# The qkv weights as third transfer of SyncE's queue, and a new order of steps on TensorE, ScalarE and VectorE

**Trace summary.** How to read it: one execution, slowest core, us unless ns; L and a number is a source line. 1 busy time by engine, 2 the same in 40 slices (tenths; PEclk the granted TensorE clock), 3 DMA queues, 4 the chain that set the end, 5 groups by cost and what they waited for, 6 DMA issues and landing times.

```text
span 169.3 us, 2854 instructions; the slowest of 8 cores (168.0 to 169.3 us)
## 1 busy us (share of the span) xinstructions
PE 162.0 (96%) x1020; PEld 118.7 (70%) x1020; DVE 142.6 (84%) x242; ACT 139.6 (82%) x154; POOL 16.4 (10%) x31
## 2 busy tenths in 40 slices
PE   6789999799999999999999999999999999999993
PEld 6568868465567866576785765847865588899993
DVE  1759999999989996999999849699899859997614
ACT  3347699999999999899998998999979995699500
POOL 4365400452000000000000000000000000000000
PEclk9959999999999999999999999999999999999999
DMA  5793370000008500000000024000006000000002
GB/s 153 196 328 133 110 136 4 0 0 0 6 0 269 226 0 0 6 0 0 0 0 0 4 68 180 4 0 2 0 4 248 0 0 0 4 2 4 0 0 62
DMA packets 5293, 9.09 MB, mean 54 GB/s; under 512 B 416, under 2 KB 3232, under 8 KB 4768
## 3 DMA queue, kind: packets, MB, share of 16 engines
q1 hardware_dynamic: 5136, 8.72, 16.6%
q10 hardware_dynamic: 144, 0.20, 0.3%
HBM read 8.65 MB, written 0.26 MB: 53 GB/s over the span
## 4 chain that ended last, share of the span: by engine, by line
PE 80%; DVE 10%; DMA 7%; issue 1%; ACT 0%; DVEq 0%
PE ring L271 16%; PE ring L273 15%; PE ring L272 15%; PE pvb L372 9%; PE ring L450 6%; DMA work<-wq_t 5%; PE ring L358 3%; PE bank L391 2%; PE bank L404 2%; PE pvb L450 2%; PE bank L392 2%; PE bank L393 2%; DMA x<-x_own 2%; DVE xn_other L652 2%; PE bank L298 1%; DVE stats L637 1%
## 5 line engine op out<-in xcount | busy, mean ns | idle before, releaser
L549 ACT ACTIVATE E<-ring 128x1024 f32<-128x1024 f32 x56 | 55.8, 1031 | 5.6 <-PE ring L273 4.4
L736 DVE SCALAR_TENSOR_TENSOR acc<-E,acc 128x1024 f32<-128x1024 f32 x48 | 58.0, 1220 | 2.6 <-ACT E L549 2.0
L271 PE MATMUL ring<-phi_h,xT_h 128*128 128x512 f32 x112 | 45.7, 408 | 0.0
L273 PE MATMUL ring<-phi_h,xT_l 128*128 128x512 f32 x112 | 43.8, 391 | 0.0
L272 PE MATMUL ring<-phi_l,xT_h 128*128 128x512 f32 x112 | 43.7, 390 | 0.0
L542 ACT ACTIVATE probs<-ring 128x1024 f32<-128x1024 f32 x32 | 31.3, 1030 | 2.5 <-PE ring L358 2.1
L271 PEld LDWEIGHTS ring<-phi_h,xT_h 128*128 128x128 f32 x112 | 21.0, 188 | 8.4 <-issue 3.2
L273 PEld LDWEIGHTS ring<-phi_h,xT_l 128*128 128x128 f32 x112 | 21.0, 188 | 4.7
L272 PEld LDWEIGHTS ring<-phi_l,xT_h 128*128 128x128 f32 x112 | 21.1, 188 | 3.7
L372 PE MATMUL pvb<-probs,V 128*32 128x512 f32 x128 | 16.6, 602 | 0.0
L450 PE MATMUL ring<-y,LT 128*128 128x129 f32 x96 | 13.2, 275 | 0.0
(11 more groups left out here) (125 smaller groups left out, 221.0 us busy)
## 6 DMA issues: line engine op xcount, KB each, us to landing
W_sb<-W SPq DMA_DIRECT2D x4, 1024.0 KB, 6.3
W_sb<-x_rest SPq DMA_DIRECT2D x7, 256.0 KB, 8.8
acc<-phi SPq DMA_DIRECT2D x4, 256.0 KB, 6.0
y<-b SPq DMA_DIRECT2D x4, 256.0 KB, 6.6
x<-x_own SPq DMA_DIRECT2D x1, 256.0 KB, 3.0
out<-x SPq DMA_DIRECT2D x4, 64.0 KB, 1.6
work<-wq_t ACTq DMA_DIRECT2D x1, 192.0 KB, 8.5
wp<-wp_t SPq DMA_DIRECT2D x1, 64.0 KB, 8.2
```

The lines of the kernel that those rows point to most:

```text
L271: nc.tensor.matmul(dst, st_h, mv_h, start=True, stop=False)
L273: return nc.tensor.matmul(dst, st_l, mv_h, start=False, stop=True)
L549: nc.scalar.activation(E[:, d % E_RING, :], src, ACT.Exp).then_inc(ring_read, 1)
L736: nc.vector.scalar_tensor_tensor(out=dst, in0=E[:, d % E_RING, :], scalar=MOST, in1=dst, op0=ALU.min, op1=ALU.add).then_inc(sum_out, 1)
```

**Old kernel.**

| what | value |
|---|---|
| time, median of 2 runs | 171.91 us |
| the profiled execution: its own time | 171.14 us |
| its span on the slowest core | 169.3 us |
| spans of the 8 cores | 168.0 to 169.3 us |
| TensorE (matmuls) busy | 162.0 us, 96% |
| VectorE busy | 142.6 us, 84% |
| ScalarE busy | 139.6 us, 82% |
| GpSimd busy | 16.4 us, 10% |
| chain that ended last, by engine | TensorE 80%, VectorE 10%, DMA 7% |
| qkv weights in that chain | DMA 5% |
| qkv weights, 192 KB, issue to landing | 8.5 us |

**Task.**

```python
def reference(x, w_qkv, w_proj, phi, W, b):
    xn = layernorm(x)                                   # (8, 512, 128)
    # attention, per batch and head
    q, k, v = heads(xn @ w_qkv.T)                       # 16 heads of 8
    q, k = q * rsqrt(mean(q*q) + 1.19e-7), k * rsqrt(mean(k*k) + 1.19e-7)
    y = softmax(q @ k.T * 8 ** -0.5) @ v
    Vn = v / max(norm(v), 1e-12)
    y = y - sum(y * Vn) * Vn
    attn = merge(y) @ w_proj.T
    # soft experts
    logits = einsum('bmd,dnp->bmnp', xn, phi)           # 64 experts x 32 slots
    dispatch = softmax(logits, axis=0)                  # over the 8 batches
    combine = softmax(logits over all (n, p))
    slots = einsum('bmd,bmnp->bnpd', xn, dispatch)
    out = einsum('bnpd,bmnp->bmd', einsum('bnpd,nde->bnpe', slots, W) + b, combine)
    return x + attn + out
```

**Change tried.** The transfer of the qkv weights leaves ScalarE, together with ScalarE's wait for the own tokens ahead of it. It is now issued by SyncE, third after the own tokens and the first part of phi, and the transfers of phi parts 1 and up and of the other batches come behind it. The lists of steps of TensorE, ScalarE and VectorE have a new order. No step is added or taken away. On TensorE `qkv0` to `qkv3` now stand ahead of `L0`, and `stackT0` stands ahead of `L7` and `D0`. On VectorE `wq` stands ahead of `xT0` and `rmsA` still follows `stats3`. GpSimd's list is the same.

```diff
--- before.py
+++ after.py
@@ -70,28 +70,28 @@
 
 
 PE_TEXT = """
-    xT0 L0 L1 qkv0 qkv1 qkv2 qkv3 L2 xT1 L3 L4 L5 L6 D0 stackT0 stackT1 L7 stackT2 D1 xT2 A0 A1 xT3 stackT3 A2
-    D2 D3 D4 pv0 A3 A4 xT4 D5 pv1 A5 A6 xT5 D6 D7 pv2 A7 A8 xT6 D8 D9 A9 A10 pv3 xT7 D10 D11 D12 D13 D14 D15 A11
-    D16 D17 pv4 D18 Y0 D19 D20 pv5 A12 A13 D21 D22 D23 D24 pv6 D25 D26 D27 A14 A15 slots0 D28 D29 D30 D31 pv7
-    A16 A17 D32 D33 D34 D35 A18 A19 y0 pv8 A20 A21 Y1 D36 D37 A22 A23 pv9 D38 D39 D40 maxT D41 D42 pv10 pv11 A24
-    A25 maxB D43 A26 A27 slots1 D44 D45 D46 y1 pv12 A28 A29 D47 pv13 A30 A31 Y2 D48 D49 pv14 pv15 D50 D51 D52 Y3
-    D53 slots2 D54 D55 y2 C0 C1 AOT C2 proj C3 slots3 C4 y3 C5 C6 C7
+    xT0 qkv0 qkv1 qkv2 qkv3 L0 L1 L2 L3 L4 L5 xT1 L6 stackT0 L7 stackT1 xT2 D0 stackT2 D1 stackT3 A0 A1 xT3 D2 D3 A2
+    D4 A3 D5 A4 xT4 pv0 pv1 A5 A6 xT5 D6 D7 xT6 pv2 A7 A8 D8 D9 A9 pv3 A10 A11 xT7 D10 D11 D12 D13 D14 A12 A13 pv4 D15
+    D16 D17 D18 D19 pv5 pv6 A14 D20 Y0 D21 D22 D23 slots0 A15 A16 D24 D25 D26 D27 D28 pv7 y0 A17 D29 D30 D31 D32 D33
+    Y1 A18 A19 pv8 A20 D34 D35 D36 maxT A21 A22 pv9 A23 D37 D38 D39 D40 maxB pv10 pv11 A24 A25 D41 D42 D43 D44 A26 A27
+    slots1 D45 D46 D47 D48 D49 A28 A29 pv12 y1 pv13 A30 A31 Y2 D50 pv14 pv15 D51 D52 D53 D54 Y3 D55 slots2 C0 y2 C1 C2
+    AOT C3 slots3 C4 y3 C5 proj C6 C7
 """
 ACT_TEXT = """
-    phi0 phi1 xT0 phi2 L0 phi3 qkv0 qkv1 qkv2 qkv3 L1 L2 xT1 rmsS L3 L4 L5 values L6 D0 stackT0 stackT1 L7
-    stackT2 xT2 D1 A0 xT3 A1 A2 stackT3 D2 D3 D4 A3 xT4 A4 D5 A5 A6 xT5 D6 D7 A7 A8 D8 xT6 D9 A9 xT7 A10 own yT0
-    D10 D11 D12 squares D13 D14 D15 A11 D16 disp0 D17 D18 D19 D20 A12 A13 D21 D22 disp1 D23 D24 D25 D26 D27 A14
-    A15 disp2 D28 D29 D30 D31 A16 A17 D32 yT1 D33 D34 D35 A18 A19 A20 A21 D36 D37 A22 A23 D38 D39 disp3 D40 D41
-    D42 A24 A25 yT2 D43 A26 A27 disp4 D44 D45 D46 A28 A29 D47 A30 A31 disp5 D48 D49 yT3 D50 D51 comb0 D52 D53
-    D54 D55 comb1 disp6 disp7 comb2 comb3
+    phi0 xT0 phi1 qkv0 qkv1 qkv2 phi2 qkv3 L0 L1 phi3 rmsS L2 L3 values L4 L5 xT1 L6 stackT0 L7 stackT1 xT2 D0 stackT2
+    D1 A0 xT3 A1 D2 D3 A2 D4 stackT3 A3 xT4 D5 A4 A5 xT5 A6 D6 D7 xT6 A7 A8 D8 D9 A9 A10 xT7 A11 own D10 D11 D12 D13
+    yT0 D14 A12 A13 D15 D16 disp0 D17 D18 D19 A14 D20 disp1 D21 D22 D23 A15 A16 D24 D25 disp2 D26 D27 D28 yT1 A17 D29
+    squares D30 D31 D32 D33 A18 A19 A20 D34 D35 D36 A21 A22 A23 D37 disp3 D38 D39 D40 A24 A25 D41 D42 yT2 D43 D44 A26
+    A27 disp4 D45 D46 D47 D48 D49 A28 A29 A30 A31 D50 disp5 D51 D52 yT3 D53 D54 comb0 D55 comb1 disp6 disp7 comb2
+    comb3
 """
 DVE_TEXT = """
-    stats0 phi0 norm0 phi1 xT0 stats1 wq stats2 norm1 diff1 stats3 rmsA xT1 rmsB rmsC split0 split1 norm2 diff2
-    norm3 diff3 stats4 xT2 stats5 norm4 xT3 stats6 diff4 D0 norm5 D1 diff5 stats7 xT4 norm6 D2 diff6 D3 xT5 D4
-    D5 norm7 diff7 xT6 D6 D7 xT7 D8 D9 D10 D11 D12 D13 D14 max1 D15 max2 D16 D17 D18 D19 D20 max3 own D21 vnorm
-    Y0 low0 low1 D22 D23 D24 max4 D25 max5 D26 D27 D28 max6 D29 D30 D31 D32 slots0 low2 y0 Y1 D33 D34 max7 D35
-    D36 D37 maxT D38 D39 low3 D40 maxB sub0 D41 D42 D43 slots1 sub1 D44 low4 y1 D45 D46 sub2 D47 low5 Y2 D48 D49
-    Y3 D50 fin slots2 D51 D52 y2 D53 D54 D55 AOT low6 proj low7 sub3 slots3 y3 out
+    stats0 phi0 norm0 wq xT0 stats1 phi1 stats2 stats3 rmsA norm1 rmsB diff1 rmsC split0 norm2 xT1 diff2 split1 norm3
+    xT2 D0 diff3 stats4 stats5 D1 xT3 norm4 stats6 norm5 diff4 diff5 D2 xT4 stats7 norm6 diff6 xT5 D3 D4 norm7 D5
+    diff7 max1 xT6 D6 D7 xT7 D8 D9 max2 D10 max3 D11 D12 D13 D14 own D15 D16 low0 max4 max5 D17 D18 D19 Y0 low1 D20
+    D21 D22 D23 D24 slots0 D25 D26 y0 max6 D27 D28 D29 D30 D31 D32 D33 max7 Y1 vnorm D34 D35 low2 maxT D36 D37 D38
+    maxB D39 D40 sub0 low3 sub1 D41 D42 D43 sub2 D44 D45 slots1 y1 D46 low4 Y2 D47 D48 D49 D50 D51 low5 D52 Y3 D53 D54
+    D55 slots2 fin y2 low6 AOT low7 sub3 slots3 y3 proj out
 """
 POOL_TEXT = """
     stats0 phi2 stats1 phi3 stats2 stats3 stats4 stats5 stats6 stats7
@@ -241,9 +241,11 @@
         @block.sync
         def _(sp):
             sp.dma_start(x[:], x_own.rearrange("(p t) c -> p t c", t=TT)).then_inc(x_in, 16)
-            for name, k in (("phi", 0), ("phi", 1), ("rest", 0), ("phi", 2), ("rest", 1), ("phi", 3), ("rest", 2),
+            for name, k in (("phi", 0), ("wq", 0), ("rest", 0), ("phi", 1), ("rest", 1), ("phi", 2), ("rest", 2), ("phi", 3),
                             ("rest", 3), ("rest", 4), ("rest", 5), ("rest", 6)):
-                if name == "phi":
+                if name == "wq":
+                    sp.dma_start(wq_raw, wq_t).then_inc(wq_in, 16)
+                elif name == "phi":
                     sp.dma_start(phi_raw[:, k * CW:(k + 1) * CW], phi[k]).then_inc(phi_in[k], 16)
                 else:
                     sp.dma_start(x_stage[:, k], x_rest[k].rearrange("(p t) c -> p t c", t=TT)).then_inc(rest_in[k], 16)
@@ -590,8 +592,6 @@
                 nc.scalar.activation(part, part, ACT.Exp).then_inc(weights_out, 1)
 
             nc.scalar.preload_act_table_set("natural_log_exp_and_others")
-            act.wait_ge(x_in, 16)
-            act.dma_start(wq_raw, wq_t).then_inc(wq_in, 16)
             for step in ACT_PLAN:
                 name, n = step
                 if name == "phi":
```

**Effect.** Run time went down by 0.76%.

The kernel after takes 170.60 us, the median of 13 runs (170.13 to 171.70), and the kernel before 171.96 us (12 runs beside it). The ratio is 0.9924, with a 95% interval of 0.9903 to 0.9946: 1.3 us faster. The predicted time was 170.8 us, a gain of 1.1 us.

A forecast was written before the change was run, and what follows sets the result against it. The prediction took TensorE to bound the kernel, with only idle or half-clock time in the opening recoverable: about 1.3 us gained, about 0.2 us given back, net 1.1 us, so 171.9 becomes 170.8 us, range 169.3 to 172.2 us.

The forecast's parts named there:

- Bound by TensorE behind the opening: From 40 to 60 us TensorE is busy for all 20 us; only its idle or half-clock time in the opening can come back.
- neither way to a loss that the prediction named: Waits in the long middle stretch, or a clock low for longer between qkv products; either costs 2 us, giving 172.8 us.
- the ring of three places: Long middle stretch, ScalarE and VectorE over 95% busy: the new order makes this ring wait, costing 2 us, giving 172.8 us.
- the clock was low for no longer: Opening: gaps between the qkv products would keep the clock low for longer, costing 2 us and giving 172.8 us.
- The idle time of 1.1 us from 29 to 40 us goes: Opening: most of the 1.12 us TensorE loses behind VectorE goes, with smaller gaps about 1.3 us in all.
- The sum of 1.1 us: Net gain forecast: about 1.3 us of TensorE idle time, about 0.2 us given back; 171.9 becomes 170.8 us.
- The 0.2 us that the qkv products were to lose in waits on ScalarE's copies: Half-clock stretch of the opening: the four qkv products wait a little on ScalarE's copies, giving about 0.2 us back.
- Weights by 7 us: Opening: as third transfer the qkv weights land by about 7 us instead of 12.3, so VectorE splits them without a wait.
- The squares at 14.5 us: VectorE in the opening: the squares that feed the head norm start near 14.5 us instead of 17.48 us.
- The transposed heads some 2 us sooner: End of the opening's chain: the transposed heads, at 25.19 us before, come some 2 us sooner.
- The half clock keeps its 3.5 us: Opening: TensorE's stretch at a clock of 0.51 keeps its 3.5 us, as TensorE is as idle before it as before.
- The later order moves nothing: Behind the opening: the reordering moves nothing that the prediction can see in a TensorE that was already full.

**Why the prediction was right, and where its steps were off.**

**The main cause: weights that come early, and an order that uses them at once.** VectorE's chain to the attention heads sets the opening, and the old kernel began it late: VectorE waited 0.4 to 1.5 us for the qkv weights on the eight cores of the page's execution, and in another execution with the old opening 0.7 to 3.0 us, where the core with 3.0 us had the longest span, 172.2 us against 168.5 to 170.7 us. The time is that of the slowest core, so it pays for the worst landing. With the change no core waits for the weights, and VectorE starts the squares of the head norm at 14.3 us instead of 17.5 us.

The traces show that this chain sets the time. A core ends a nearly fixed time after TensorE starts to transpose the heads:

| kernel (all cores read) | squares start, us | heads start, us | from the heads to the end, us |
|---|---|---|---|
| before | 16.1 to 17.5 | 23.8 to 25.2 | 144.0 to 144.4 |
| after | 12.9 to 14.3 | 22.9 to 24.6 | 144.5 to 144.8 |
| new order, transfer not moved | 15.8 to 19.0 | 26.1 to 29.6 | 144.5 to 144.7 |
| after, first norm of another batch ahead of the squares | 17.7 to 19.1 | 27.0 to 29.6 | 144.5 to 144.7 |
| after in the opening, old order behind it | 13.0 to 13.9 | 23.0 to 24.3 | 145.4 to 145.7 |

In the profiled executions the heads start 1.0 us sooner with the change, as a mean of the eight cores, and what follows takes 0.4 us longer: some 1.5 us for D0, which the old order did ahead of the heads, less TensorE's idle time of 0.7 to 1.1 us from 29 to 40 us, which is gone. That makes the 0.6 us by which the mean span fell. Where the old order stayed, but for two swaps in one run, and only the transfer moved or was issued sooner, the wait for the weights was gone and the squares started no sooner: at 16.6 to 20.3 us on the cores of three such runs, each of them slower than before, and the span was the start of the squares plus 151.8 to 152.1 us on every core, as in the kernel before.

Each part is needed. The runs that follow were taken on several chips, where the kernel before took 171.5 to 172.5 us; each percentage compares runs on one chip. With the transfer moved alone the kernel took 173.26 us, 0.5% slower than before; with the new order alone 175.7 us, 1.8% slower; with both in the opening alone and the old order behind it 171.64 us, 0.35% faster. With the whole change but VectorE's first norm of another batch put back ahead of the squares it took 175.87 us, 2.6% slower than before, and with L0 and L1 (two steps of the core's own logits) put back ahead of qkv no gain was seen (ratio 1.003, interval 0.999 to 1.008). The whole change gives 0.9924.

**Why the transfer alone lost.** A transfer that lands sooner makes others land later. The weights were issued 2.1 us sooner and went from 8.5 to 4.9 us between issue and landing, but the parts of phi behind them came later: with the transfer moved alone ScalarE could take the second part at 8.9 us and the third at 12.1 us on one core, 7.0 and 9.3 us on the page before. ScalarE had the second part ahead of the own tokens, so TensorE waited 2.3 us instead of 0.7 us on one core. That wait isn't what cost the time: with it mended by two swaps (the own tokens ahead of the second part of phi on ScalarE and VectorE) the kernel was still 0.7% slower than before. What is left is GpSimd. It had the third part ahead of the inverse deviation that VectorE's first norm needs: with the two swaps VectorE waited 1.4 us there on three cores, and on the other five its split of the weights ran beside GpSimd's subtraction and a step of it took 1.1 to 1.5 us instead of 0.3 to 0.6 us. Either is about as much as the weights gave. The new order does the squares in that time. No run took GpSimd's part away in the old order, so this half is read from the traces; in the new order, where the norm was put ahead of the squares, the wait for GpSimd alone was 2.8 to 3.7 us. With the weights issued at once on ScalarE's queue, in the old order, the own tokens landed at 5.4 us instead of 3.5 to 4.1 us on one core, the first other batch 2.1 us late on the slowest, and the kernel was 0.8% slower. By the Trainium skill, "DMA: Bandwidth & Descriptors", section "Issuing engines are not separate DMA queues", all such transfers run on the same 16 DMA engines and interleave; the trace agrees, as this transfer on ScalarE's queue held up those on SyncE's.

**Bound by TensorE behind the opening: right.** From 40 to 154 us TensorE was busy for 113.99 of 114 us after, as before. So neither way to a loss that the prediction named came about: the ring of three places made TensorE wait nowhere in this stretch, and on the page's core the clock was low for no longer.

**The idle time of 1.1 us from 29 to 40 us goes: right in its place, wrong in the sum.** TensorE is busy for all 11.00 us there now. But on the core of the page it waits 0.77 us before the transposed heads at 24.55 us, where that wait was 0.34 us, and it was busy for 7.23 instead of 7.85 us from 17 to 25 us. The two stretches together give 0.50 us, not 1.1. The rest of the 1.3 us doesn't show between these two traces, since the profiled execution of before (171.14 us) was faster than any of the 12 timed runs. Over all 14 executions after, the mean span of a core is 168.1 us; over 11 and 7 executions of the kernel before on two other chips it is 169.0 and 168.9 us, so 0.9 us rather than the 0.6 us of the two traces. Executions in which the weights come later than on the page are a source of it that was seen (the core of 172.2 us above); how often they come, no trace counts. The step that failed is to take one page for the typical run. The sum of 1.1 us came out near 1.3 us partly by luck: the idle time was put too high, the spread was left out, and the two errors have opposite signs. The 0.2 us that the qkv products were to lose in waits on ScalarE's copies didn't show: the list of TensorE's waits on the page's core has none for them.

**Weights by 7 us: right** (issued at 1.65 us and 4.9 us under way on the core of the page; the split at 7.3 to 8.3 us had no wait on any core). **The squares at 14.5 us: right**, 14.3 us on the core of the page and 12.9 to 14.3 us on all. **The transposed heads some 2 us sooner: wrong**, 0.64 us on the core of the page and 1.0 us as a mean of the eight. Of the 3.16 us by which the squares on the page's core start sooner, 0.84 us went to the squares themselves, 2.03 us instead of 1.19 us beside GpSimd. Another 1.7 us went to the other batch's norm (2.10 us) and difference (0.69 us) that the new order puts inside the head norm, less what stood there before.

**The half clock keeps its 3.5 us: right on the page's core, and it isn't the whole story.** Before, the granted clock was 0.51 from 9 to 12.5 us on the core of the page; after, it was 0.66 over the same stretch, with the low part about a microsecond later (0.50 from 11 to 13.5 us). But only some cores have the stretch: four of eight have a mean clock of 0.99 after, with spans of 168.1 to 169.1 us, and the four at 1.00 have 167.4 to 168.1 us (before, three of eight had 0.99). In the old opening late weights can bring a second such stretch: on the core that waited 3.0 us TensorE worked for 0.54 us of the 2 us from 13 to 15 us, and the clock was 0.50 again from 16 to 19 us. That core's mean clock was 0.98. In 27 executions of the kernel before on one chip 23 of the 216 cores had such a mean; with the new opening and early weights 3 of 96 had it there, and after, in 14 executions, none of 112 had less than 0.988. On two other chips, though, the kernel before had only 1 of 88 and 0 of 56 such cores, so how much this tail gave in the comparison of 1.3 us stays open. It was missing from the prediction.

**The later order moves nothing: small, but not shown to be nothing.** The old lists have the steps D (logit differences) in 24 unbroken runs on TensorE, the new ones in 20. From the start of a run to the start of the next step, read from the trace of the page's core, one D takes 1.56 us, two take 2.93, five take 7.0. From 36 us on the 51 steps cost 73.3 us before and 72.2 us after; the steps pv (weighted values) cost 0.5 us less in pairs, but there are more single A steps (attention scores), which cost 1.1 us more. That leaves about 0.5 us. With the new order only behind the opening, and the transfer not moved, the kernel measured 0.9995 (0.9967 to 1.0024), with waits of its own where the two orders meet. How much of the 0.4% between the new opening alone (0.9965) and the whole change (0.9924) belongs to it stays open: the two were measured on different chips, the heads start as early in both, and the 0.9 us by which the kernel with the old order behind the new opening takes longer from there are 0.44 us of a wait of its own and a rest of the size of this count.

**What to carry to other kernels.**

The DMA engines are one resource in an opening that is full of transfers: to put one forward is to put others back, so the order of every engine's steps must follow the new order of landings, that of an in-order helper such as GpSimd included. Look at the wait for a transfer on all cores and in more than one execution before pricing it; the slowest core pays for the worst one. And a step that was put forward has to be followed to its consumer: 3.2 us at the start of this chain were 0.64 us at its end. Where the bounding engine is full behind one point, measure when that point starts on every core: here the spans followed it.

**What the runs showed of the hardware.**

VectorE slowed down beside GpSimd. The squares, a product of two operands in SBUF, took 1.19 us with no such work beside them and 2.03 us when GpSimd had begun to subtract a part of phi 0.34 us earlier, and the same four scalings of a batch took 1.09 to 1.12 us alone and 2.10 us beside it. It goes the other way too: a step on the inverse deviation that takes GpSimd 0.20 us elsewhere took 1.09 us in the kernel before, where VectorE had begun the squares 0.16 us earlier, and both ended within 0.1 us of each other. The Trainium skill, "GPSIMD Engine Reference", section "1. Specifications", states that GpSimd's SBUF interfaces are shared with VectorE, with contention for VectorE's instructions with two SBUF inputs or in a two-port mode; the rows agree. From the kernel before and after:

```profile
17.64 1.09 POOL L900 TENSOR_TENSOR rstd<-mean_var,eps 128x4 f32<-128x4 f32 x1 [1.48 <-DVE mean_var L640]
...
15.23 1.18 POOL L900 TENSOR_TENSOR rstd<-mean_var,eps 128x4 f32<-128x4 f32 x1
```

A single step A costs TensorE as much as two. In the kernel its two matmuls read one half of stackT's 128 partitions, and those of the next step read the other half. Alone, from the kernel after, where the next matmul starts 0.32 us later:

```profile
34.88 0.39 PE L360 MATMUL ring<-stackT 32*128 32x512 f16 x2
...
35.20 0.50 PE L273 MATMUL ring<-phi_h,xT_h 128*128 128x512 f32 x1
```

Two together, from the kernel before, also 0.32 us:

```profile
38.28 0.39 PE L358 MATMUL ring<-stackT 32*128 32x512 f16 x4
...
38.60 0.66 PE L298 MATMUL bank<-ident,dx 128*128 128x128 f32 x4
```
